# First self-attention taken by pairs of units, with transposes in the scores' own PSUM banks

## The chip, the cores and the metric

The kernel runs on the eight cores of one Trainium2 chip. Each core works on two of the sixteen batch elements with all the weights and exchanges nothing with the others. The metric is the device time of the slowest core in microseconds.

## The reference

The network has one self-attention layer of its own kind, two cross-attention layers and an MLP. The change touches the first of these alone (`z` is the input, `u` the context, B = 16, 128 channels, 256 positions; positions below 128 use the first weight set, the others the second):

```python
h = einsum('od,bdl->bol', Wq_list[i], z[:, :, s:e]) + einsum('od,bdl->bol', Wi_list[i], u[:, :, s:e])
q, k, v = split(concat(chunks), 3, axis=1)              # 16 heads of 64
score = einsum('bndi,bndj->bnij', q + r_w_bias, k) * SCALE
prob = softmax(score, axis=-1)
attn_vec = einsum('bnij,bndj->bndi', prob, v)
x = layer_norm(einsum('od,bol->bdl', Wo, attn_vec) + bo + z)
...
x = x + cross_attention(layer_norm(x), ctx)             # twice, 16 heads of 128
x = x + gelu(layer_norm(x) @ w_fc1 + b_fc1) @ w_fc2 + b_fc2
```

All of it is float32. To multiply in float32 accuracy on TensorE's fast format (fp32r), a weight is split into a high and a low part, and a product is three matmuls (high x low, low x high, high x high).

## The kernel before, in words

Every engine has its instruction stream written by hand, and waits on counting semaphores. The first attention runs over 16 units `s`: a unit is a pair of heads `p = s // 2` (halves A and B, 64 channels each) for one batch element `b = s % 2`. A unit has these steps:

- `scores0` (TensorE, L1017): twelve fp32r matmuls of 64 rows, A and B side by side in the array, into bank 2 (A) and bank 3 (B).
- VectorE takes the two maxima (L833), ScalarE four exponentials with their sums (L606), VectorE the reciprocals (L844) and the scaled A half (L848), POOL the scaled B half (L477), which waits for VectorE's.
- `transposes0` (TensorE, L1032): four transposes of A into bank 4, four of B into bank 5; VectorE copies bank 4 out (`pt_a`, L764), ScalarE bank 5 (`pt_b`, L556).
- `weighted0` (L1047): probabilities times values into bank 6; `av_high` (ScalarE, L561) and `av_low` (VectorE, L759) split the result; `out_product0` adds the output projection into bank 7, once for a pair.

Between these steps TensorE does projections into banks 0 and 1 (`project`, L163 to L165): `q0` and `k0` of coming pairs, eight `v0` jobs of values, and at the end the first jobs of the cross attention (`FILL`). ScalarE and VectorE empty them (`evac`).

Weights come as pieces of 128x1024 through four raw buffers filled from SP's queue. ScalarE makes the high part of a piece (`split`, L516), VectorE and POOL share the low part (L729: 448 columns, L441: 576; the first two `v0` pieces are VectorE's alone). SP may load a piece when the one four places before it has been split.

The order is fixed by tables: `SPLIT_SELF` and `SPLIT_LATE` say at which unit a piece is split, `SELF_STEPS` which projections belong to a unit, `SHIFT_STEP` and `CONTEXT_STEP` when the value biases are stored and when the context is split. TensorE goes through the units one by one: the scores of unit `s` wait for the exponentials of unit `s - 1`, because both use banks 2 and 3. In the same step it does the transposes of unit `s - 1`, and in every second step the weighted values of the two units of the pair `p - 2`, and its output product. The transposed probabilities have four buffers for each half.

## Time and profile before

| | us |
|---|---|
| three runs | 254.40, 254.65, 254.85 (median 254.65) |
| profiled execution: own time | 254.37 |
| profiled execution: span of the slowest core (4) | 252.5 |
| spans of the eight cores | 250.5 to 252.5 |
| granted TensorE clock, mean of each core | 0.999 to 1.000 |

| engine | busy us | share of the span |
|---|---|---|
| PE (TensorE matmul) | 243.2 | 96% |
| ACT (ScalarE) | 186.7 | 74% |
| DVE (VectorE) | 175.1 | 69% |
| POOL (GpSimd) | 100.6 | 40% |

The times in the views are from the start of the span of the slowest core. A row of the timeline gives start, duration, engine, line, operation, output and inputs, shapes and count; in brackets stands the engine's idle time before it, and what ended it. Matmuls overlap in the array, so their durations add up to more than the time that passes: their starts are what to read. The first projections begin at about 5 us, the first scores at 16.0; the bridge to the first cross-attention layer begins at about 99.

### The profile page before, as it was taken

To read this page: it belongs to the slowest core of one execution; us is meant where nothing else is said; L and a number is where in the kernel's file an instruction comes from. 1 tells how busy PE (TensorE), PEld (TensorE's weight loads), DVE (VectorE), ACT (ScalarE), POOL (GpSimd) and SP (SyncE) were. 2 spreads that over 40 slices of the span, in tenths; PEclk is the share of its full clock that TensorE was granted. 3 is DMA by queue.
4 is the path that set the end of the run, shared out by engine and by line. 5 is a ranking of instruction groups with operands and counts; after the bars stand their busy time and mean duration, and the time that the engine had idled before them with its cause. 6 is when DMAs were issued, how large, how long until landed. Compare 5 with 4: busy or idle time off the path is not lost.

```text
span 252.5 us, 5656 instructions; the slowest of 8 cores (250.5 to 252.5 us)
## 1 busy us (share of the span) xinstructions
PE 243.2 (96%) x1952; PEld 220.7 (87%) x1952; DVE 175.1 (69%) x381; ACT 186.7 (74%) x489; POOL 100.6 (40%) x108
## 2 busy tenths in 40 slices
PE   6999899999999999999999999999999999998895
PEld 6786879787877878789899999999999999998895
DVE  1268697878578986558766776976965699965641
ACT  3269887797678986664887878976778899964490
POOL 0004672334234444423483344642268365720010
DMA  6962537624020242062394624377444267800001
GB/s 150 285 238 104 166 129 141 162 76 165 1 87 0 86 164 90 8 243 85 109 228 165 169 90 160 105 208 95 140 169 164 88 190 209 62 3 1 0 3 42
DMA packets 10075, 30.17 MB, mean 119 GB/s; under 512 B 1120, under 2 KB 2880, under 8 KB 10048
## 3 DMA queue, kind: packets, MB, share of 16 engines
q1 hardware_dynamic: 9616, 28.25, 38.7%
q10 hardware_dynamic: 432, 1.57, 2.9%
q8 instruction: 16, 0.26, 0.4%
q14 instruction: 11, 0.09, 0.1%
HBM read 29.54 MB, written 0.28 MB: 118 GB/s over the span
## 4 chain that ended last, share of the span: by engine, by line
PE 74%; ACT 9%; DVE 8%; DMA 4%; issue 3%; SPq 1%; POOL 0%; DVEq 0%; ACTq 0%
PE bank L163 15%; PE bank L165 13%; PE bank L164 13%; PE bank L1047 6%; PE bank L1177 5%; PE bank L1092 5%; PE bank L1017 5%; PE bank L1032 4%; DMA raw<-in_w 4%; PE bank L1083 3%; DVE short_lo L729 2%; ACT pB L606 1%; ACT pA L606 1%; ACT short_hi L516 1%; ACT v_sb L667 1%
## 5 line engine op out<-in xcount | busy, mean ns | idle before, releaser
L441 POOL TENSOR_TENSOR short_lo<-raw,short_hi 128x576 fp32r<-128x576 f32 (+1 forms) x28 | 37.5, 1339 | 33.3 <-ACT short_hi L516 32.9
L477 POOL TENSOR_TENSOR pB<-pB,rsumB 128x512 f32<-128x512 f32 x16 | 17.4, 1089 | 56.7 <-DVE pA L848 56.7
L516 ACT ACTIVATE short_hi<-raw 128x1024 fp32r<-128x1024 f32 x30 | 31.9, 1064 | 1.4 <-DMA raw<-in_w 1.4
L729 DVE TENSOR_TENSOR short_lo<-raw,short_hi 128x448 fp32r<-128x448 f32 (+2 forms) x30 | 29.6, 987 | 3.8 <-ACT short_hi L516 3.8
L464 POOL TENSOR_TENSOR v_sb<-v_sb,c_rsum 128x256 f32<-128x256 f32 x32 | 19.6, 611 | 31.8 <-DVE c_rsum L813 31.8
L667 ACT ACTIVATE v_sb<-bank,c_nmax 128x129 f32<-128x129 f32 x64 | 23.0, 365 | 8.8 <-DVE c_nmax L907 8.3
L441 POOL TENSOR_TENSOR long_lo<-raw,long_hi 128x384 fp32r<-128x384 f32 (+1 forms) x17 | 20.5, 1203 | 7.9 <-ACT long_hi L516 7.6
L163 PE MATMUL bank<-q0h,long_hi 128*128 128x256 f32 x64 | 20.6, 321 | 0.5 <-DVE v_sb L754 0.5
L904 DVE COPY v_sb<-bank 128x256 f32<-128x256 f32 x32 | 13.6, 425 | 9.9 <-PE bank L1083 9.0
L1177 PE MATMUL bank<-k_sb,v_sb 128*128 128x129 f32 x128 | 19.9, 277 | 0.2
L1092 PE MATMUL bank<-v_sb 128*128 128x128 f32 x128 | 19.5, 274 | 0.1
L661 ACT ACTIVATE av_hi<-bank,small 128x256 fp32r<-128x256 f32 x32 | 15.2, 476 | 5.8 <-PE bank L1092 4.7
L163 PE MATMUL bank<-c_lo,short_hi 128*128 128x256 f32 x64 | 19.3, 301 | 0.0
L543 ACT ACTIVATE k_sb<-bank,small 128x256 f32<-128x256 f32 x32 | 13.4, 474 | 7.7 <-PE bank L165 7.4
L163 PE MATMUL bank<-short_lo,c_hi 128*128 128x256 f32 x64 | 18.4, 288 | 0.3 <-DVE short_lo L729 0.3
L163 PE MATMUL bank<-long_lo,av_hi 128*128 128x256 f32 x64 | 18.3, 286 | 0.4 <-DVE av_lo L805 0.4
L805 DVE SCALAR_TENSOR_TENSOR av_lo<-bank,small,av_hi 128x256 fp32r<-128x256 f32 x32 | 15.4, 480 | 4.3 <-ACT av_hi L661 3.8
L516 ACT ACTIVATE long_hi<-raw 128x1024 fp32r<-128x1024 f32 x17 | 18.0, 1061 | 0.0
L164 PE MATMUL bank<-c_hi,short_lo 128*128 128x256 f32 x64 | 18.0, 281 | 0.0
L606 ACT ACTIVATE pA<-bank,nmaxA 128x256 f32<-128x256 f32 x32 | 14.8, 471 | 4.3 <-DVE nmaxA L833 4.2
L164 PE MATMUL bank<-q0h,long_lo 128*128 128x256 f32 x64 | 18.0, 281 | 0.0
L165 PE MATMUL bank<-c_hi,short_hi 128*128 128x256 f32 x64 | 18.0, 281 | 0.0
(166 smaller groups left out, 861.0 us busy)
## 6 DMA issues: line engine op xcount, KB each, us to landing
raw<-in_w SPq DMA_DIRECT2D x47, 512.0 KB, 3.6
v_sb<-in_w_halves SPq DMA_DIRECT2D x4, 256.0 KB, 7.7
v_sb<-shift_dram ACTq DMA_DIRECT2D x2, 512.0 KB, 5.0
u_raw<-in_out_biases SPq DMA_DIRECT2D x6, 128.0 KB, 8.5
shift<-shift_dram SPq DMA_DIRECT2D x1, 512.0 KB, 7.2
shift<-shift_dram ACTq DMA_DIRECT2D x1, 512.0 KB, 8.0
X<-in_x SPq DMA_DIRECT2D x1, 256.0 KB, 3.1
u_raw<-in_u SPq DMA_DIRECT2D x1, 256.0 KB, 6.1
```

The costliest lines, as they stand in the source:

```text
L163: pe.matmul(out, w_hi, m_lo, start=start, stop=False, skip_group_check=skip)
L164: pe.matmul(out, w_lo, m_hi, start=False, stop=False, skip_group_check=skip)
L165: return pe.matmul(out, w_hi, m_hi, start=False, stop=stop, skip_group_check=skip)
L441: pool.tensor_tensor(lo[:, cut], raw_of(piece)[:, cut], hi[:, cut].bitcast(F32), ALU.subtract).then_inc(split_lo_pool, 1)
L464: pool.tensor_tensor(cp[i][:, :, 0:P], cp[i][:, :, 0:P], factor, ALU.mult).then_inc(norm_done, 1)
L477: pool.tensor_tensor(probs[1][b][:], probs[1][b][:], factor, ALU.mult).then_inc(normB_done, 1)
L516: act.activation(hi[:, cut], raw_of(piece)[:, cut], ACT.Copy).then_inc(split_hi_act, 1)
L606: ins = act.activation(probs[x][b][:, it, :], SB[x][:, L * it:L * it + L], ACT.Exp, bias=nmax[x][:, b, it:it + 1], accum_out=sums[x][:, b, ...
L667: ins = act.activation(cp[u % 3][:, b, :], SB[u % 2][:, 256 * b:256 * b + P + 1], ACT.Exp, bias=c_nmax[:, u % 3, b:b + 1], accum_out=c_sum ...
L729: dve.tensor_tensor(lo[:, cut], raw_of(piece)[:, cut], hi[:, cut].bitcast(F32), ALU.subtract).then_inc(split_lo_dve, 1)
L1092: ins = pe.matmul(weighted(u)[:, P * b:P * b + P], v_sb[:, b, P * (h - 3):P * (h - 3) + P], cpT[u % 2][:, b, :], start=True, stop=True)
L1177: ins = pe.matmul(SB[u % 2][:, 256 * b:256 * b + P + 1], q_sb[u % 2][:, b, :], k_sb[:, h - 1, b, :], start=True, stop=True)
```

## The change

A pair of units becomes the step. TensorE computes the scores of both units one after the other: the even one into banks 2 and 3, the odd one into banks 4 and 5 (`pair_bank`). The transposes of a unit go into its own scores' banks, once the exponentials have read them. In a pair `p` TensorE does: both scores (in pair 0 two value projections between), the weighted values of pair `p - 1`, two projections (`inner`), both transposes, more projections (`outer`), the output product of pair `p - 1`. VectorE takes all four maxima, then both norms, then the rest; ScalarE both exponentials, then the rest. The transposed probabilities have two buffers for each half instead of four. The pieces are split at other places, early, in the middle, late or last in a pair; POOL does the early and middle pieces ahead of its two norms. The context's DMA moves from after the shift and bias loads of unit 6 to the beginning of pair 1. Arithmetic and instruction counts stay.

```diff
-SPLIT_LATE = {1: [("wo0",)]}
-SPLIT_SELF = {0: [("v0", 0, 1)], 1: [("qk", 2)], 2: [("qk", 3)], 3: [("v0", 1, 0)], 4: [("qk", 4)], 6: [("qk", 5)],
-              7: [("v0", 1, 1)], 8: [("qk", 6)], 10: [("qk", 7)], 12: [("kv", 0, 0)], 13: [("kv", 0, 1)], 14: [("kv", 0, 2)],
-              15: [("kv", 0, 3)]}
+SPLIT_SELF = [([("v0", 0, 1)], [("qk", 2)], [], [("wo0",)]), ([("qk", 3)], [], [("v0", 1, 0)], []),
+              ([], [("qk", 4)], [("v0", 1, 1)], []), ([], [("qk", 5)], [], []), ([], [("qk", 6)], [("qk", 7)], []),
+              ([], [], [("kv", 0, 0)], []), ([], [("kv", 0, 1)], [("kv", 0, 2)], []), ([], [("kv", 0, 3)], [], [])]
...
+SELF_JOBS = [([("v0", 0, 0, 0), ("v0", 0, 0, 1)], [("v0", 0, 1, 0), ("v0", 0, 1, 1)], [("k0", 2)]),
+             ([], [("q0", 2), ("k0", 3)], []),
+             ([], [("q0", 3), ("v0", 1, 0, 0)], [("k0", 4), ("v0", 1, 0, 1)]),
+             ([], [("q0", 4), ("v0", 1, 1, 0)], [("k0", 5)]),
+             ([], [("q0", 5), ("v0", 1, 1, 1)], [("k0", 6)]),
+             ([], [("q0", 6), ("k0", 7)], []),
+             ([], [("q0", 7), FILL[0][0]], []),
+             ([], [FILL[0][1], FILL[0][2]], [])]
...
-        probsT = [[sb(f"pT{x}{i}", [P, 2, L]) for i in range(4)] for x in "AB"]
+        probsT = [[sb(f"pT{x}{i}", [P, 2, L]) for i in range(2)] for x in "AB"]
...
+        def pair_bank(s, x):
+            return (SB, TB)[s % 2][x]
...
         # SP
+                if p == 1:
+                    sp.dma_start(c_raw[:], d["ctxT"]).then_inc(ctx_in, 16)
+                load(sum(len(part) for part in SPLIT_SELF[p]))
...
         # POOL
+            for p, (early, middle, late, last) in enumerate(SPLIT_SELF):
+                for piece in early + middle:
+                    split(piece)
+                for b in range(B):
...
+                    pool.tensor_tensor(probs[1][b][:], probs[1][b][:], factor, ALU.mult).then_inc(normB_done, 1)
+                for piece in late + last:
+                    split(piece)
...
         # ScalarE
+            for p in range(PAIRS):
+                (early, middle, late, last), (between, inner, outer) = SPLIT_SELF[p], SELF_JOBS[p]
+                for piece in early + (middle if p else []):
+                    split(piece)
+                if p == CONTEXT_PAIR:
+                    act.wait_ge(ctx_in, 16)
+                    act.activation(c_hi[:], c_raw[:], ACT.Copy).then_inc(c_hi_ready, 1)
+                exps0(2 * p)
+                for job in between:
+                    evac(job)
+                for piece in middle if p == 0 else []:
+                    split(piece)
+                exps0(2 * p + 1)
+                evac(inner[0])
+                if p:
+                    av_high(p - 1)
+                evac(inner[1])
+                pt_b(2 * p)
+                for piece in late:
+                    split(piece)
+                pt_b(2 * p + 1)
+                for piece in last:
+                    split(piece)
+                for job in outer:
+                    evac(job)
...
         # VectorE
+            for p in range(PAIRS):
+                (early, middle, late, last), (_, inner, outer) = SPLIT_SELF[p], SELF_JOBS[p]
+                maxima0(2 * p)
...
+                maxima0(2 * p + 1)
+                if p:
+                    for piece in early:
+                        split(piece)
+                norm0(2 * p)
+                for piece in middle:
+                    split(piece)
...
+                norm0(2 * p + 1)
+                evac(inner[0])
+                if p:
+                    av_low(p - 1)
+                pt_a(2 * p)
+                pt_a(2 * p + 1)
+                evac(inner[1])
+                for piece in late + last:
+                    split(piece)
+                for job in outer:
+                    evac(job)
...
         # TensorE
             def scores0(s):
-                if s:
-                    pe.wait_ge(exp0_done, 2 * s)
+                wait(pe, ptA_ready, s - 1)
+                wait(pe, ptB_ready, s - 1)
...
+            for p, (between, inner, outer) in enumerate(SELF_JOBS):
+                scores0(2 * p)
+                for job in between:
+                    project(job)
+                scores0(2 * p + 1)
+                if p:
+                    weighted0(2 * p - 2)
+                    weighted0(2 * p - 1)
...
+                for job in inner:
+                    project(job)
+                transposes0(2 * p)
+                transposes0(2 * p + 1)
+                for job in outer if p > 1 else []:
+                    project(job)
+                if p:
+                    out_product0(p - 1)
+                for job in outer if p <= 1 else []:
+                    project(job)
```

(`SPLIT_SELF` has for each pair the pieces early, middle, late and last; `SELF_JOBS` the projections between the scores, inner and outer.)

How this moves instructions is shown at three places. The first is TensorE in the middle of the first attention: before, the second half of pair 2 and the beginning of pair 3 (L1017 scores, L1032 transposes, L163 the first matmul of a projection or output product; `k0l`, `q0h` are low and high parts, `pA0` a probability tile).

```order
L1017 MATMUL bank2<-k0l0,q0h0 128x256 [waits exp0_done,k0_lo_ready,q0_ready]
L1017 MATMUL bank3<-k0l0,q0h0 128x256
...
L163 MATMUL bank1<-z_lo,short_hi0 128x256 [waits v0_ready,split_lo_pool,split_lo_dve]
...
L1032 MATMUL bank4<-small,pA0 128x128 [waits ptA_ready,normA_done]
L1032 MATMUL bank4<-small,pA0 128x128 x3
L1032 MATMUL bank5<-small,pB0 128x128 [waits ptB_ready,normB_done]
L1032 MATMUL bank5<-small,pB0 128x128 x3
L163 MATMUL bank7<-av_lo,long_hi0 128x512 [waits split_lo_pool,split_lo_dve,av0_lo_ready]
...
L1017 MATMUL bank2<-k0l1,q0h1 128x256 [waits exp0_done,k0_lo_ready,q0_ready]
```

And of the changed kernel pair 3 (its L1045 and L1055 are scores and transposes, L1070 the weighted values, L161 a projection):

```order
L1045 MATMUL bank2<-k0l1,q0h1 128x256 [waits ptA_ready,ptB_ready,k0_lo_ready,q0_ready]
...
L1045 MATMUL bank4<-k0l1,q0h1 128x256 [waits ptA_ready,ptB_ready,k0_lo_ready,q0_ready]
...
L1070 MATMUL bank6<-pTA0,v0_sb 64x256 [waits ptB_ready,av0_lo_ready,ptA_ready,v0_ready]
...
L161 MATMUL bank1<-z_lo,short_hi0 128x256 [waits k0_lo_ready,split_lo_pool,split_lo_dve]
...
L161 MATMUL bank0<-short_lo1,z_hi 128x512 [waits v0_ready,split_lo_pool,split_lo_dve]
...
L1055 MATMUL bank2<-small,pA0 128x128 [waits normA_done]
...
L1055 MATMUL bank3<-small,pB0 128x128 [waits normB_done]
...
L1055 MATMUL bank4<-small,pA1 128x128 [waits normA_done]
...
L1055 MATMUL bank5<-small,pB1 128x128 [waits normB_done]
```

The second scores have moved from behind a projection and transposes to directly behind the first, in banks 4 and 5. The scores wait for copies of transposed probabilities instead of exponentials, and the transposes for the norms alone.

The second place is VectorE in pair 3, before (unit 6; L764 `pt_a`, L833 maxima, L743 the k evacuation, L729 a split, L759 `av_low`, L844 and L848 the norm):

```order
L764 COPY pTA0<-bank4 128x512
L833 TENSOR_REDUCE nmaxA<-bank2 128x2
L833 TENSOR_REDUCE nmaxB<-bank3 128x2
L743 SCALAR_TENSOR_TENSOR k0l0<-bank0,k0h0 128x512
L729 TENSOR_TENSOR short_lo4<-raw2,short_hi4 128x448
L759 TENSOR_TENSOR av_lo<-bank6,av_hi 128x512
L844 RECIPROCAL rsumA<-sumsA 128x2
L844 RECIPROCAL rsumB<-sumsB 128x2
L848 TENSOR_SCALAR pA0<-pA0,rsumA 128x256 x2
```

and in the changed kernel (both units; L841 maxima, L849 and L853 the norm, L741 a split, L751 the q evacuation, L771 `av_low`, L776 `pt_a`):

```order
L841 TENSOR_REDUCE nmaxB<-bank3 128x2
L841 TENSOR_REDUCE nmaxA<-bank4 128x2
L841 TENSOR_REDUCE nmaxB<-bank5 128x2
L849 RECIPROCAL rsumA<-sumsA 128x2
L849 RECIPROCAL rsumB<-sumsB 128x2
L853 TENSOR_SCALAR pA0<-pA0,rsumA 128x256 x2
L741 TENSOR_TENSOR short_lo2<-raw0,short_hi2 128x448
...
L853 TENSOR_SCALAR pA1<-pA1,rsumA 128x256 x2
L751 SCALAR_TENSOR_TENSOR q0l0<-bank1,small,q0h0 128x512
L771 TENSOR_TENSOR av_lo<-bank6,av_hi 128x512
L776 COPY pTA0<-bank2 128x512
L776 COPY pTA1<-bank4 128x512
```

The split has moved from between maxima and norm of one unit to between the norms of two, and evacuation, `av_low` and both copies stand behind the second norm.

The third place is POOL at the beginning of the first attention, before (L477 the norm of the B half, L441 its part of a split):

```order
L477 TENSOR_TENSOR pB0<-pB0,rsumB 128x512
L441 TENSOR_TENSOR short_lo2<-raw2,short_hi2 128x576
L477 TENSOR_TENSOR pB1<-pB1,rsumB 128x512
L441 TENSOR_TENSOR long_lo0<-raw3,long_hi0 128x576
L441 TENSOR_TENSOR short_lo3<-raw0,short_hi3 128x576
```

and in the changed kernel (L481 and L444):

```order
L444 TENSOR_TENSOR short_lo2<-raw2,short_hi2 128x576
L481 TENSOR_TENSOR pB0<-pB0,rsumB 128x512
L481 TENSOR_TENSOR pB1<-pB1,rsumB 128x512
L444 TENSOR_TENSOR long_lo0<-raw3,long_hi0 128x576
L444 TENSOR_TENSOR short_lo3<-raw0,short_hi3 128x576
```

The split of the first qk piece has moved from between the two norms of pair 0 to ahead of both.

## Rows read from the trace of the kernel before

**Rows 1.** Page, part 1: busy us, share of the span, instructions.

```profile
PE 243.2 (96%) x1952; PEld 220.7 (87%) x1952; DVE 175.1 (69%) x381; ACT 186.7 (74%) x489; POOL 100.6 (40%) x108
```

**Rows 2.** Timeline of PE, 14 to 50 us: start, duration, what, idle before.

```profile
20.49 0.39 PE L1017 MATMUL bank<-k0l,q0h 64*128 64x256 f32 x2 [0.57 <-ACT pB L606]
...
25.71 0.35 PE L163 MATMUL bank<-z_lo,short_hi 128*128 128x256 f32 x1 [0.41 <-ACT v_sb L535]
...
31.11 0.39 PE L1017 MATMUL bank<-k0l,q0h 64*128 64x256 f32 x2 [0.33 <-ACT pB L606]
...
34.98 0.39 PE L1017 MATMUL bank<-k0l,q0h 64*128 64x256 f32 x2 [0.40 <-ACT pB L606]
```

**Rows 3.** Timeline of PE, 45.5 to 57 us: pair 3, the first of each group.

```profile
45.80 0.39 PE L1017 MATMUL bank<-k0l,q0h 64*128 64x256 f32 x2
46.02 0.28 PE L1017 MATMUL bank<-k0h,q0l 64*128 64x256 f32 x2
46.14 0.28 PE L1017 MATMUL bank<-k0h,q0h 64*128 64x256 f32 x2
...
46.70 0.43 PE L1047 MATMUL bank<-pTA,v_sb 128*64 128x256 f32 x1
...
48.58 0.50 PE L163 MATMUL bank<-short_lo,z_hi 128*128 128x512 f32 x1
...
50.08 0.60 PE L1032 MATMUL bank<-small,pA 128*128 128x128 f32 x4
...
50.87 0.36 PE L163 MATMUL bank<-z_lo,short_hi 128*128 128x256 f32 x1
...
52.48 0.39 PE L1017 MATMUL bank<-k0l,q0h 64*128 64x256 f32 x2
...
53.38 0.39 PE L163 MATMUL bank<-z_lo,short_hi 128*128 128x256 f32 x1
...
55.71 0.48 PE L163 MATMUL bank<-av_lo,long_hi 128*128 128x512 f32 x1
...
56.59 0.39 PE L1017 MATMUL bank<-k0l,q0h 64*128 64x256 f32 x2
```

**Rows 4.** Timeline of PE, 82.5 to 84 us: transposes, then scores.

```profile
83.08 0.60 PE L1032 MATMUL bank<-small,pB 128*128 128x128 f32 x4
83.80 0.39 PE L1017 MATMUL bank<-k0l,q0h 64*128 64x256 f32 x2
```

**Rows 5.** Timelines of ACT, DVE and POOL, 81 to 86 us: steps of a unit.

```profile
81.72 0.47 ACT L606 ACTIVATE pA<-bank,nmaxA 128x256 f32<-128x256 f32 x1
...
83.43 0.23 ACT L606 ACTIVATION_READ_ACCUMULATOR pB<-bank,nmaxB 128x1 f32 x1
...
83.77 0.60 DVE L848 TENSOR_SCALAR pA<-pA,rsumA 128x256 f32<-128x256 f32 x2
...
84.50 1.04 POOL L477 TENSOR_TENSOR pB<-pB,rsumB 128x512 f32<-128x512 f32 x1 [2.26 <-DVE pA L848]
...
84.88 0.68 DVE L833 TENSOR_REDUCE nmaxA<-bank 128x2 f32<-128x512 f32 x1
...
85.73 0.47 ACT L606 ACTIVATE pA<-bank,nmaxA 128x256 f32<-128x256 f32 x1
```

**Rows 6.** Timelines of POOL and DVE, 14 to 38 and 177 to 182 us.

```profile
22.35 1.42 POOL L441 TENSOR_TENSOR short_lo<-raw,short_hi 128x576 fp32r<-128x576 f32 x1
...
22.68 1.57 DVE L729 TENSOR_TENSOR short_lo<-raw,short_hi 128x448 fp32r<-128x448 f32 x1
...
180.01 0.54 DVE L787 TENSOR_SCALAR q0h<-bank,small 128x256 fp32r<-128x256 f32 x1
...
180.28 1.44 POOL L441 TENSOR_TENSOR short_lo<-raw,short_hi 128x576 fp32r<-128x576 f32 x1 [6.18 <-ACT short_hi L516]
```

**Rows 7.** Timeline of ACT, 76 to 79 us, and page, part 6: DMA issues to landing.

```profile
77.83 0.64 ACT L616 ACTIVATE c_hi<-c_raw 128x512 fp32r<-128x512 f32 x1
...
raw<-in_w SPq DMA_DIRECT2D x47, 512.0 KB, 3.6
```

More of the change, by code:

```diff
@@ L69 @@
 STEPS = H + 4
-RING = SPLIT_AHEAD + in_steps({s: SPLIT_SELF.get(s, []) + SPLIT_LATE.get(s, []) for s in range(UNITS)}, UNITS) + SPLIT_BRIDGE
+RING = SPLIT_AHEAD + [piece for parts in SPLIT_SELF for part in parts for piece in part] + SPLIT_BRIDGE
 RING += in_steps(SPLIT_CROSS[0], STEPS) + SPLIT_BETWEEN + in_steps(SPLIT_CROSS[1], STEPS)
@@ L130, in cross_jobs @@
     return found + ([CROSS_FILL[ly][h]] if h in CROSS_FILL[ly] else [])
-JOBS = AHEAD + [job for step in SELF_STEPS for job in step] + BRIDGE
+JOBS = AHEAD + [job for parts in SELF_JOBS for part in parts for job in part] + BRIDGE
 JOBS += [job for h in range(STEPS) for job in cross_jobs(0, h)] + BETWEEN
@@ L587, in _, with exps0 @@
             evac(AHEAD[3])
-            for s in range(UNITS):
+            def exps0(s):
                 p, b = divmod(s, 2)
-                if p >= 1:
-                    pt_b(s - 2)
-                for job in SELF_STEPS[s - 1] if s else []:
-                    if job[0] in ("q0", "k0"):
-                        evac(job)
-                for piece in SPLIT_SELF.get(s, []):
-                    split(piece)
-                if b == 0 and p >= 2:
-                    av_high(p - 2)
                 for x in range(2):
```

125 lines of the change are left out of this document (35 added, 90 removed).

## The prediction

> **What bounds the kernel now.** I read the page first: TensorE is busy for 243.2 of the 252.5 us [rows 1]. Matmuls are pipelined, so that share does not say that TensorE is at its own pace. The timeline does. Inside one group, score matmuls of 256 columns start 0.12 us apart (46.02 and 46.14 in [rows 3]), though each is shown as 0.28 long. Whatever lies between two groups beyond such a step is a wait, or the cost of changing from one kind of work to the next.
>
> Only the first attention (from about 16 to 105 us) is touched, so I looked there for waits of TensorE. [Rows 2] has the four that the profile counts as idle: 0.57, 0.41, 0.33 and 0.40, together 1.71 us. In three of them the scores wait for the exponentials of the unit before (all units use banks 2 and 3), in one a projection waits for ScalarE to empty its bank. A wait also costs the overlap of 0.28 against 0.12, some 0.16 each, so 1.71 + 4 x 0.16 = 2.35 us; less a little for the ordinary change of work I take 2.3. After 35 us no more idle time is shown, yet [rows 4] has one wait: the last four transposes start at 83.08 and need 4 x 0.11 = 0.44, so the scores could start at 83.52 and start at 83.80, after the last exponential has ended at 83.66 (83.43 + 0.23 in [rows 5]). This occurs three times between 72 and 94 us: 0.8 us. Waits in all: 3.1 us.
>
> The rest of the stage is TensorE's own work. [Rows 3] is pair 3: scores 0.90, weighted values of two units 1.88, a value projection 1.50, transposes 0.79, a q projection 1.61, scores 0.90, a k projection with transposes 2.33, output product 0.88: 10.79 us from 45.80 to 56.59 with no wait in it.
>
> **The change part by part.** *Scores of both units next to each other.* Twelve score matmuls start in twos, six steps of 0.12 = 0.72 where the group takes 0.90: it pays 0.10 at its first step (0.22 from 45.80 to 46.02) and 0.08 at its end [rows 3]. Two groups side by side pay that once: 1.62. Transposes side by side lose a little, since those that hand over to a projection take 0.79 for 8 x 0.11 = 0.88; a projection that hands over to another takes 1.54 (2.33 - 0.79). Pair 3 becomes 1.62 + 1.88 + 1.54 + 1.50 + (0.88 + 0.79) + 1.54 + 0.88 = 10.63 instead of 10.79: 0.16 less, over eight pairs 1.3 us. Bounds: nothing (the saving at the scores does not show) and 2.0 (the transposes lose nothing).
>
> *The waits that go.* Scores of a second unit have banks 4 and 5 of their own and no longer wait for exponentials. All 3.1 us go.
>
> *The waits that come.* TensorE now does both units' transposes late in the pair, and the second unit's B half is due when TensorE has done 1.62 + 1.88 + 1.54 + 1.50 + 0.88 + 0.44 = 7.8 us (rounded down) after the pair began. When is it ready? From [rows 4, 5]: scores begin at 83.80, the first maximum at 84.88 (1.08 later), the first exponential at 85.73 (1.93 later); four exponentials take from 81.72 to 83.66, 1.94, and the next unit's can begin 1.8 after the first's (the last read begins after 1.71). So the second unit's exponentials end at 1.93 + 1.8 + 1.94 = 5.7. From there VectorE's norm runs from 83.77 to 84.37 and POOL's from 84.50 to 85.54, which is 1.9 after the exponentials; with a step to TensorE it is 5.7 + 1.9 + 0.1 = 7.7. That is 0.1 before it is due: a regular pair (3, 4, 5, 7) waits for nothing, by a hair. The split piece that VectorE now does between the two norms lies in time in which it would wait for exponentials.
>
> Four pairs are not regular. *Pair 0*: POOL now splits the first qk piece ahead of its two norms (third order listing). ScalarE has that piece's high part at about 21.7 (two exponential groups' worth of work, two evacuations and the piece itself after 17.9), and POOL's part takes 1.42, to 23.3. VectorE's part waits for POOL's as in [rows 6], where it began at 22.68 and ended at 24.25, 0.48 after POOL's: now at 23.8 or 23.9. POOL's norms follow at 24.95 and 26.0, so the last transposes start at 26.1, where TensorE's own work (scores 0.90, two value projections 3.0, scores 0.90, two more 3.0, transposes 1.3, from 16.0) has them at 25.1: 1.0 to 1.1 more. If VectorE's norm waits for POOL too, it starts at 23.3 instead of 22.3 and the last transposes at 26.95: 2.0. No row has a norm (L848) beside POOL work in this stage. The nearest rows disagree: the split, which reads and writes SBUF as the norm does, waits; a TENSOR_SCALAR that reads a bank ran its 0.54 with POOL beside it from half way on (180.01 in [rows 6]). I take 1.6, between them, and keep 1.1 and 2.0. *Pair 1* gets its maxima 0.5 late (output weights and a k evacuation stand before them on VectorE), and its exponentials end 6.05 instead of 5.7 after the scores: 0.25 to 0.5, taken as 0.4. *Pairs 2 and 6* follow a late piece (v0, kv). POOL's 1.42 of it begins 0.1 to 0.2 before the pair's scores, VectorE's part ends 0.48 after that, at 1.7 to 1.8, and the first maximum is due at 1.1. Less the 0.1 in hand that is 0.5 and 0.6. Waits that come: 1.6 + 0.4 + 0.5 + 0.6 = 3.1, between 2.2 and 4.0, and up to 0.3 more in a regular pair.
>
> The Trainium skill (SBUF — State Buffer, section Who interferes with whom) states that a tensor_scalar from SBUF to SBUF can run in a mode that needs the port pair which VectorE shares with GpSimd, and that the later of the two then waits for the whole instruction. By that rule the norm waits, pair 0 costs 2.0 and pair 1 0.5, and the sum is 0.5 us less of a gain. The trace shows such a wait for the split alone, 1.57 long.
>
> *Context and weights sooner.* They cost and bring nothing: ScalarE uses the context at 77.83 with no idle time ahead of that row [rows 7], so its landing is hidden now. The transfer moves ahead of later ring pieces on SP's queue, which land 3.6 us after issue [rows 7] and are wanted a pair later, some 10 us; with that cover gone ScalarE would be held for at most those 3.6 us, once. Half the transposed buffers: the copies of a pair must wait for the weighted values of the pair before, which TensorE has done at 3.5 us of the pair, well before the transposes.
>
> Sum: 3.1 + 1.3 - 3.1 = **1.3 us** faster. What follows hangs on TensorE and moves along. The profiled execution took 254.37, 0.28 under the median of 254.65; from the median the forecast is 253.3.
>
> **The rivals.** *Hardly any wait comes* (0.15): the late maxima stay hidden and pair 0 costs its lower bound. For it: what is in hand in every regular pair. The gain is 3.1 + 1.3 - 1.1 = 3.3, or 4.4 with no wait at all: 250.3 to 251.4, up to 252.5 with a part of it.
>
> *Norms wait behind POOL everywhere* (0.21), as the split does in [rows 6]: 2.0 and 0.5 in pairs 0 and 1, 1.1 in pairs 2 and 6, and some 0.1 in each of six pairs whose second norm meets POOL's first. 3.1 + 1.3 - (2.5 + 1.1 + 0.6) = 0.2, so 254.45: no change. The same time comes if the side-by-side scores save nothing. The skill's rule above speaks for this rival.
>
> *The second unit ends every pair* (0.22), the slower side: both units' maxima, exponentials, norms and copies now lie between one set of scores and the transposes, where before TensorE had another unit's scores and projections between the steps. If a maximum, a norm or a copy comes 0.4 later than I sum, each of eight pairs waits 0.3: 2.4 us lost against 1.3 gained, 255.75. The point from which it decides is 7.8 + 0.16 us for the last transposes: beyond that a pair is longer than now. For it: only 0.1 is in hand, and one VectorE split held up by POOL costs more than that. Against: POOL's norm takes 1.04 where nothing disturbs it.
>
> *That the change does nothing* would need the scores to go on waiting; the first order listing shows that their wait for exponentials is gone.
>
> **How the numbers follow.** My forecast has 0.42 and is 252.5 to 254.1. A measurement here can tell about 0.2%, 0.5 us. Faster: 0.42 + 0.15 = 0.57. Same: 0.21. Slower: 0.22. The range leaves out 0.1 at either end: it cuts the first rival at 251.3 and the slower case at 255.7.
>
> **What would show it.** Right: no wait of scores for exponentials, two score groups in about 1.62, pair 3 from scores to scores in 10.5 to 10.8, the last transposes of unit 1 at 26 to 27 us. Wrong: transposes that wait for POOL's norm in pairs 3, 4, 5 and 7 by over 0.3, or scores that wait for a copy.

## The result and the profile after

The changed kernel took 252.82 us in the median of six runs, the one before 254.75 beside it. Some runs are slow, with a lower granted clock on some cores (0.82 to 0.89 in two of these six), and ratios go by the others. The ratio here is 0.9898 (0.9857 to 0.994); two later comparisons gave 0.9959 (0.9918 to 1.0) and 0.9923 (0.9894 to 0.9952). It is faster, by 0.4 to 1.0%, though one of the three intervals reaches 1.0. The forecast was 253.3 us, 1.3 us less; the two medians lie 1.9 apart. The profiled execution took 252.12, its span is 250.2 (core 3). The page, part 1, of the changed kernel:

```profile
PE 241.1 (96%) x1952; PEld 220.6 (88%) x1952; DVE 176.4 (70%) x381; ACT 187.0 (75%) x489; POOL 103.0 (41%) x108
```

TensorE has 2.1 us less than in [rows 1], POOL 2.4 more for the same instructions. Two marks cut out the part that the change touches, the first scores and the matmul of the mean behind the last output product. On the profiled core of the kernel before (timeline of PE, core 4):

```profile
16.00 0.39 PE L1017 MATMUL bank<-k0l,q0h 64*128 64x256 f32 x2
...
108.45 0.59 PE L1149 MATMUL bank<-X,mean_w 128*128 128x512 f32 x1
```

and of the changed kernel (core 3):

```profile
15.62 0.39 PE L1045 MATMUL bank<-k0l,q0h 64*128 64x256 f32 x2
...
106.07 1.13 PE L1171 MATMUL bank<-X,mean_w 128*128 128x512 f32 x2 [0.61 <-DVE X L895]
```

Between the marks 92.45 has become 90.45: **2.0 us** less. The 0.38 by which the first scores came sooner is no part of the change: on the eight cores of one execution they start anywhere from 13.4 to 15.6. What follows the mean matmul takes 144.1 to 144.2 in both.

What TensorE waits for (the list of waits, PE, changed kernel: us in total, times, longest; lines outside the first attention left out):

```profile
PE bank L1055 <- POOL pB L481: 2.0, 4, 0.7
...
PE bank L1171 <- DVE X L895: 0.6, 1, 0.6
```

No wait of scores for exponentials is left ([rows 2] had three). The transposes (L1055) wait for POOL's norm instead, four times, and the mean matmul waits for VectorE's addition to X, which it did not before. Pair 3 has no wait; the first matmul of each group on PE, to set against [rows 3]:

```profile
49.78 0.39 PE L1045 MATMUL bank<-k0l,q0h 64*128 64x256 f32 x2
...
51.41 0.43 PE L1070 MATMUL bank<-pTA,v_sb 128*64 128x256 f32 x1
...
53.29 0.39 PE L161 MATMUL bank<-z_lo,short_hi 128*128 128x256 f32 x1
...
54.83 0.40 PE L161 MATMUL bank<-short_lo,z_hi 128*128 128x512 f32 x1
...
56.22 0.60 PE L1055 MATMUL bank<-small,pA 128*128 128x128 f32 x4
...
57.88 0.36 PE L161 MATMUL bank<-z_lo,short_hi 128*128 128x256 f32 x1
...
59.40 0.40 PE L161 MATMUL bank<-av_lo,long_hi 128*128 128x512 f32 x1
...
60.20 0.39 PE L1045 MATMUL bank<-k0l,q0h 64*128 64x256 f32 x2
```

1.63 + 1.88 + 1.54 + 1.39 + 1.66 + 1.52 + 0.80 = 10.42, where the prediction had 1.62 + 1.88 + 1.54 + 1.50 + 1.67 + 1.54 + 0.88 = 10.63 and the kernel before 10.79. It lies under the 10.5 to 10.8 that the prediction named as its sign. The form of the array (rows times columns in use) stands in each row: scores are `64*128`, weighted values `128*64`, all else `128*128`. A pair of the kernel before passes five borders between forms (into and out of each scores group, out of the values), one of the changed kernel three; counted over the whole stretch it is 43 and 26. Two borders less are worth 0.37 here, 0.18 each.

Where the time was given back. The transposes of pair 0 with what feeds them (timelines of PE, POOL and DVE, changed kernel):

```profile
23.29 0.60 PE L1055 MATMUL bank<-small,pA 128*128 128x128 f32 x4
24.62 0.66 PE L1055 MATMUL bank<-small,pB 128*128 128x128 f32 x4 [0.73 <-POOL pB L481]
25.11 0.60 PE L1055 MATMUL bank<-small,pA 128*128 128x128 f32 x4
26.21 0.65 PE L1055 MATMUL bank<-small,pB 128*128 128x128 f32 x4 [0.50 <-POOL pB L481]
26.62 0.36 PE L161 MATMUL bank<-z_lo,short_hi 128*128 128x256 f32 x1
...
21.29 1.43 POOL L444 TENSOR_TENSOR short_lo<-raw,short_hi 128x576 fp32r<-128x576 f32 x1 [20.17 <-ACT short_hi L520]
23.28 1.28 POOL L481 TENSOR_TENSOR pB<-pB,rsumB 128x512 f32<-128x512 f32 x1 [0.56 <-DVE pA L853]
...
21.88 1.25 DVE L853 TENSOR_SCALAR pA<-pA,rsumA 128x256 f32<-128x256 f32 x2
```

They take 3.33 where pair 3's take 1.66: 1.67 of waiting. VectorE's norm, 0.60 for its two instructions in [rows 5], takes 1.25 beside POOL's split. By the same sum pair 1 waits 0.23, pair 2 0.51, pair 6 0.71, pairs 3, 4, 5 and 7 nothing. Behind the last pair (DVE, POOL):

```profile
103.50 1.86 DVE L741 TENSOR_TENSOR long_lo<-raw,long_hi 128x448 fp32r<-128x448 f32 x1
105.28 0.74 DVE L895 SCALAR_TENSOR_TENSOR X<-bank,small,X 128x512 f32<-128x512 f32 x1
...
103.35 1.52 POOL L444 TENSOR_TENSOR long_lo<-raw,long_hi 128x576 fp32r<-128x576 f32 x1 [2.56 <-ACT long_hi L520]
```

A split that meets POOL's share of the same piece takes 1.86, and the addition stands behind it: the projection ahead of the mean matmul takes 2.16 to the next start (103.91 to 106.07) where 1.40 would do (102.20 to 103.60 on core 0 of the run with the addition first below), 0.76. Given back in all: 1.67 + 0.23 + 0.51 + 0.71 + 0.76 = 3.9. So 2.0 + 3.9 = 5.9 went.

### The profile page after: what moved, and what is told of

It reads as the page before. It is cut to its first block, busy times and chain, and to the rows that moved or that the text cites. A ratio compares the mean times of both kernels' runs of the same rounds, so it can differ in the third digit from the quotient of the medians.

```text
span 250.2 us, 5643 instructions; the slowest of 8 cores (248.0 to 250.2 us)
## 1 busy us (share of the span) xinstructions
PE 241.1 (96%) x1952; PEld 220.6 (88%) x1952; DVE 176.4 (70%) x381; ACT 187.0 (75%) x489; POOL 103.0 (41%) x108
## 4 chain that ended last, share of the span: by engine, by line
PE 67%; DVE 15%; ACT 9%; issue 4%; POOL 2%; DMA 2%; SPq 0%; DVEq 0%; ACTq 0%; POOLq 0%
PE bank L161 13%; PE bank L163 12%; PE bank L162 12%; PE bank L1199 5%; PE bank L1115 5%; PE bank L979 3%; DVE short_lo L741 3%; PE bank L1045 3%; PE bank L1070 3%; PE bank L1055 3%; PE bank L1106 3%; ACT pB L602 3%; ACT pA L602 2%; DVE pA L853 2%; DMA v_sb<-in_w_halves 2%
## 5 line engine op out<-in xcount | busy, mean ns | idle before, releaser
L444 POOL TENSOR_TENSOR short_lo<-raw,short_hi 128x576 fp32r<-128x576 f32 (+1 forms) x28 | 37.9, 1355 | 61.5 <-ACT short_hi L520 61.3
L741 DVE TENSOR_TENSOR short_lo<-raw,short_hi 128x448 fp32r<-128x448 f32 (+2 forms) x30 | 28.6, 954 | 2.1 <-ACT short_hi L520 1.9
L481 POOL TENSOR_TENSOR pB<-pB,rsumB 128x512 f32<-128x512 f32 x16 | 18.4, 1152 | 20.0 <-DVE pA L853 18.3
L444 POOL TENSOR_TENSOR long_lo<-raw,long_hi 128x384 fp32r<-128x384 f32 (+1 forms) x17 | 20.5, 1208 | 11.7 <-ACT long_hi L520 11.5
L161 PE MATMUL bank<-q0h,long_hi 128*128 128x256 f32 x64 | 20.6, 322 | 0.4 <-DVE v_sb L766 0.4
L547 ACT ACTIVATE k_sb<-bank,small 128x256 f32<-128x256 f32 x32 | 13.5, 475 | 8.4 <-PE bank L163 8.1
L161 PE MATMUL bank<-c_lo,short_hi 128*128 128x256 f32 x64 | 19.1, 298 | 0.0
L161 PE MATMUL bank<-long_lo,av_hi 128*128 128x256 f32 x64 | 18.3, 286 | 0.4 <-DVE av_lo L817 0.4
L161 PE MATMUL bank<-short_lo,c_hi 128*128 128x256 f32 x64 | 18.4, 287 | 0.3 <-DVE short_lo L741 0.3
L741 DVE TENSOR_TENSOR long_lo<-raw,long_hi 128x640 fp32r<-128x640 f32 (+1 forms) x17 | 16.7, 983 | 2.6 <-ACT long_hi L520 2.6
```

What stands on the lines that cost most here:

```text
L161: pe.matmul(out, w_hi, m_lo, start=start, stop=False, skip_group_check=skip)
L444: pool.tensor_tensor(lo[:, cut], raw_of(piece)[:, cut], hi[:, cut].bitcast(F32), ALU.subtract).then_inc(split_lo_pool, 1)
L481: pool.tensor_tensor(probs[1][b][:], probs[1][b][:], factor, ALU.mult).then_inc(normB_done, 1)
L741: dve.tensor_tensor(lo[:, cut], raw_of(piece)[:, cut], hi[:, cut].bitcast(F32), ALU.subtract).then_inc(split_lo_dve, 1)
```

## The experiments

Steps on TensorE in us, medians over the eight cores of each profiled execution: from the unit 1 scores to pair 1 (marked 0), then pairs 1 to 6 from scores to scores, pair 7 with all that follows up to the mean matmul, and the whole from the first scores. The step from the first scores to those of unit 1 has no column, so the columns don't add up to the whole. The ratio is that to the kernel before.

| | 0 | 1 | 2 | 3 | 4 | 5 | 6 | 7 | whole | ratio |
|---|---|---|---|---|---|---|---|---|---|---|
| again | 8.75 | 9.26 | 12.30 | 10.42 | 10.42 | 9.03 | 9.73 | 16.70 | 90.49 | 0.9959 (0.9918 to 1.0) |
| again_beside | 8.73 | 9.26 | 12.30 | 10.42 | 10.42 | 9.03 | 9.71 | 16.70 | 90.64 | 0.9923 (0.9894 to 0.9952) |
| qk2_vector | 8.71 | 9.26 | 12.30 | 10.42 | 10.42 | 9.03 | 9.73 | 16.70 | 90.45 | 0.9941 (0.9924 to 0.9959) |
| pool_order | 9.10 | 9.21 | 12.37 | 10.42 | 10.42 | 9.03 | 9.72 | 16.70 | 90.85 | one run |
| scores_apart | 8.76 | 9.61 | 12.29 | 10.77 | 10.76 | 9.39 | 9.68 | 17.06 | 92.19 | one run |
| context_late | 8.74 | 9.26 | 12.30 | 10.42 | 10.42 | 9.03 | 9.73 | 16.70 | 90.48 | one run |
| x_add_first | 8.74 | 9.26 | 12.30 | 10.42 | 10.42 | 9.03 | 9.72 | 15.94 | 89.72 | 0.9904 (0.9872 to 0.9935) |
| late_deferred | 8.74 | 9.26 | 12.38 | 10.42 | 10.42 | 9.03 | 9.56 | 16.94 | 90.51 | 0.9928 (0.9895 to 0.9962) |
| outer_between | 8.02 | 10.69 | 12.08 | 10.41 | 10.40 | 9.01 | 9.73 | 16.71 | 90.96 | one run |
| waits_out | 8.04 | 10.68 | 12.39 | 10.41 | 10.40 | 9.01 | 9.05 | 15.94 | 89.79 | 0.9896 (0.9872 to 0.9919) |
| fitted | 8.03 | 9.77 | 12.56 | 10.41 | 10.40 | 9.01 | 9.05 | 15.94 | 89.05 | 0.9874 (0.9858 to 0.9891) |
| fitted_again | 8.00 | 9.17 | 11.96 | 10.41 | 10.40 | 9.01 | 9.05 | 15.93 | 87.85 | 0.9799 (0.9775 to 0.9823) |

**The changed kernel again**, twice, unedited.

> The changed kernel as it is, beside which the other runs are read. My account of it: against the kernel before it saves about 6 us of waits and hand-overs on TensorE (the four waits for exponentials, about 0.37 per pair in the hand-overs between groups) and gives back 3.7 (transposes of pair 0 1.6, of pair 1 0.2, of pair 2 0.5, of pair 6 0.6 to 0.7, the mean matmul behind the first attention 0.6). Expected: 252.1 to 252.6 us, ratio 0.990 (0.988 to 0.993), the same five waits within 0.2 each, and the first scores somewhere between 15.6 and 16.0 us. Rival, that the gain is a chance of the profiled run: ratio 0.996 or more, and the waits in other places.

> The changed kernel as it is once more, on the chip of the run beside it, since its two ratios to the kernel before so far, 0.9898 and 0.9959, lie apart while the steps on TensorE agree within 0.1. Theory (what the change does is the 1.9 us between the first scores and the mean matmul, 92.4 to 90.5, and the rest of the difference is when the first weights land, which moves the first scores between 13.4 and 17.7 us from core to core): the typical core again takes 90.5 within 0.1, the mean over the cores' spans is 1.5 to 2.2 us under that of the kernel before, and the ratio is 0.990 to 0.995. Rival (the kernel's gain differs from chip to chip): the steps of the pairs differ by over 0.2.

The steps repeat within 0.05 of each other, the ratios do not: 0.9959 lies outside what was expected and next to the rival's 0.996, and 90.64 lies 0.04 outside its 0.1. The first scores started between 13.5 and 16.1 us in these two executions, not between 15.6 and 16.0. The spans' mean over cores and compared runs fell from 251.23 to 249.61 and from 251.36 to 249.46, by 1.6 and 1.9. The time of the slowest core carries the start-up of that core: in the run with the context at its old place the first scores start at 13.81 on a core with a span of 248.5 and at 17.70 on one with 252.4. The step table is therefore the finer measure below.

**Scores apart.**

```diff
+                if p:
+                    weighted0(2 * p - 2)
                 scores0(2 * p + 1)
                 if p:
-                    weighted0(2 * p - 2)
                     weighted0(2 * p - 1)
```

> TensorE does the weighted values of the pair before's first unit between the two units' scores, so that scores no longer follow scores nor weighted values weighted values. Theory (a part of the gain is in hand-overs, a group being shorter by 0.05 to 0.1 us where it follows one of its own kind): two groups more per pair change kind, pair 3 (10.42 from scores to scores) takes 0.1 to 0.25 longer, if the transposes do not wait; since the second scores come 0.9 us later, the transposes of the second unit may wait as well, by up to 0.5, which the waits show apart from this. Rival (the gain is that of the waits alone, and order costs nothing): pair 3 takes 10.42 plus only what the waits of its transposes show, within 0.05.

Pair 3 took 10.77, 0.35 more, above the expected range, and its transposes do not wait (timeline of PE, core 0; they start 55.51, 55.95, 56.38, 56.82, 0.44 apart):

```profile
48.74 0.39 PE L1045 MATMUL bank<-k0l,q0h 64*128 64x256 f32 x2
...
49.65 0.43 PE L1070 MATMUL bank<-pTA,v_sb 128*64 128x256 f32 x1
...
50.67 0.39 PE L1045 MATMUL bank<-k0l,q0h 64*128 64x256 f32 x2
...
51.58 0.43 PE L1070 MATMUL bank<-pTA,v_sb 128*64 128x256 f32 x1
...
52.59 0.39 PE L161 MATMUL bank<-z_lo,short_hi 128*128 128x256 f32 x1
```

Scores are back to 0.91 (1.82 for two against 1.63), values are 1.01 and 1.01 against 1.88. The two extra borders return nearly all of the 0.37: hand-overs between forms are a part of the gain, and the rival, order costs nothing, falls. Pairs 3, 4, 5 and 7, whose transposes do not wait, pay 0.34 to 0.36, and so does pair 1, whose wait is as long as it was; in pairs 2 and 6 the two borders use up 0.36 of the waits of 0.5 and 0.7, and the steps stay.

**Projection between the transposes.**

```diff
                 transposes0(2 * p)
+                for job in outer[:1]:
+                    project(job)
                 transposes0(2 * p + 1)
-                for job in outer if p > 1 else []:
+                for job in outer[1:]:
```

(The place for pairs 0 and 1 behind the output product goes.)

> The projection that stands behind the transposes (pairs 0, 2, 3 and 4; the v0 one of pair 2 stays there) goes between the first and the second unit's transposes, which gives the second unit's norms 1.4 us more and makes two groups more change kind. Theory: the second unit's wait in pairs 0 (0.5) and 2 (0.5) goes, and the two steps shorten by 0.3 to 0.5 each; pairs 3 and 4, which have no wait to lose, take 0.05 to 0.2 longer (10.42 to 10.47 to 10.6). From the first scores to the mean matmul 90.5 becomes 89.6 to 90.1. Rival (the copies of the second unit's turned probabilities come later by as much, and the next scores wait for them): the waits move to the scores, and the steps stay within 0.1.

Pairs 3 and 4 took 10.41 and 10.40, not longer: more changes of kind inside the form `128*128` cost nothing. The price is thus one of the array's form, not of the kind of work. The Trainium skill (TensorEngine Tiling (Array Packing), section Key Properties) states that changing the tiling mode, not just the tile, drains TensorE; both runs fit that, at 0.18 a change of form and nothing without one. Pair 0 gained 0.73, pair 2 0.22, but pair 1 lost 1.43: with unit 1's transposes 1.4 us later, ScalarE's and VectorE's next splits stood behind their copies, and a projection (33.31, PE, core 6) and the transposes of pair 1 waited:

```profile
33.31 0.39 PE L161 MATMUL bank<-z_lo,short_hi 128*128 128x256 f32 x1 [0.57 <-DVE short_lo L741]
...
36.82 0.66 PE L1055 MATMUL bank<-small,pB 128*128 128x128 f32 x4 [0.50 <-POOL pB L481]
```

Neither theory had that; the sum, 90.96, is worse than the changed kernel's.

**Who holds up pair 0.** One kernel gives the qk piece 2 to VectorE alone, the other (second part of the diff) has POOL split it behind both norms:

```diff
-DVE_ALONE = [("v0", 0, 0), ("v0", 0, 1)]
+DVE_ALONE = [("v0", 0, 0), ("v0", 0, 1), ("qk", 2)]
...
-                for piece in early + middle:
+                for piece in early + (middle if p else []):
...
-                for piece in late + last:
+                for piece in ([] if p else middle) + late + last:
```

> The split of the qk piece 2 of pair 0 is done by VectorE alone, so POOL has none ahead of its first norm. Theory (POOL's split holds up VectorE's norm of unit 0 and then its own): that norm's two instructions take 0.60 us together, not 1.25; unit 0's wait at the transposes (0.73 ahead of its second half) goes to 0.1 or less, and unit 1's (0.50) stays about as it is, since VectorE's longer split, 1.2 us, lies between the two norms; the first self-attention shortens by 0.7 to 1.0 us, ratio to the kernel before 0.986 to 0.987. Rival (the exponentials of unit 0 are what the first transposes wait for): the norm gets shorter, the transposes begin no sooner, and the time stays within 0.2 us of the changed kernel's.

> In pair 0 POOL does its share of the qk piece 2 behind its two norms rather than ahead of them. The run on which VectorE took the whole piece shortened pair 0 by 0.1 only: POOL's first norm then took 1.88 us beside VectorE's split, and VectorE's second norm waited behind it. Theory (the two engines hold each other up whichever goes first, and the k projection behind the transposes needs the piece): the waits of the transposes of pair 0 fall from 1.2 us in all to between 0.5 and 0.9, but the projection behind them waits for POOL's share by as much or more; the step from the scores of unit 1 to those of pair 1 (8.8) comes out at 8.8 to 9.6. Rival (POOL's order alone is what costs): that step falls to 8.0 or less.

In the first of these VectorE's first norm took 0.62, as expected, and yet the step fell by only 0.04 (8.75 to 8.71), not 0.7 to 1.0 (DVE, then POOL, core 3):

```profile
20.95 0.62 DVE L853 TENSOR_SCALAR pA<-pA,rsumA 128x256 f32<-128x256 f32 x2
21.48 1.22 DVE L741 TENSOR_TENSOR short_lo<-raw,short_hi 128x1024 fp32r<-128x1024 f32 x1
...
22.81 1.20 DVE L853 TENSOR_SCALAR pA<-pA,rsumA 128x256 f32<-128x256 f32 x2
...
21.72 1.88 POOL L481 TENSOR_TENSOR pB<-pB,rsumB 128x512 f32<-128x512 f32 x1 [20.60 <-DVE pA L853]
```

POOL's norm began 0.24 into VectorE's split and took 1.88 instead of 1.04; VectorE's second norm then met the rest of it and took 1.20. Whoever came first was served. The time is the rival's, but its reason, the exponentials, is not: the norm began right after the reciprocals and its end was early, and what the transposes waited for was POOL's norm (0.70). With POOL's order turned, the step grew to 9.10: the projection behind the transposes started 1.40 after the last of them (27.58 after 26.18), since POOL's share of its piece ran from 26.09 to 27.49. So the norm does wait for POOL, as POOL does for it, and neither edit alone saves pair 0.

**Context at its old place.**

```diff
-                if p == 1:
-                    sp.dma_start(c_raw[:], d["ctxT"]).then_inc(ctx_in, 16)
...
                     load_out_bias(0)
+                    sp.dma_start(c_raw[:], d["ctxT"]).then_inc(ctx_in, 16)
```

> The load of the context goes back to where it stood before, behind the output bias in pair 3. Theory (the sooner context neither costs nor brings anything, since its first reader, ScalarE's copy in pair 5, comes long after it lands): the time from the first scores to the mean matmul stays at 90.5 within 0.1 and each pair's step within 0.05. Rival (with the context at its old place, the read in pair 5 or a weight piece queued behind it comes late, so that the move was needed or brings a part of the gain): the step of pair 5 or 6 grows by over 0.2.

All steps within 0.03, the whole 90.48: the sooner context brings and costs nothing.

**The addition first.**

```diff
             split(next(split_next))
-            split(next(split_next))
...
             dve.scalar_tensor_tensor(flat(X[:]), OUT[:], bo0[:, 0:1], flat(X[:]), ...)
+            split(next(split_next))
```

> Behind the first attention VectorE adds the output product to X before its share of the qo piece 0, not after it. Theory (that share, 1.86 us with its wait for POOL, delays the addition and through it the mean matmul): the addition begins at the end of the last output product, the mean matmul no longer waits (0.61 to 0 to 0.1), and the time falls by 0.4 to 0.6 us, ratio to the kernel before 0.987 to 0.989. Rival (the wait is then passed on: the V eviction or the variance is late by as much): the mean matmul comes sooner, but the stage ends within 0.2 us of where it did.

The mean matmul starts at the end of the projection ahead of it (103.60; its last matmul but one at 103.48), pair 7's step is 0.76 shorter, and what follows keeps its 144.1 us (median of the cores). The theory holds, with 0.76 instead of 0.4 to 0.6; the ratio, 0.9904, lies above the expected 0.987 to 0.989, with which its interval overlaps.

**Late pieces deferred.** VectorE does its share of the late pieces of pairs 1 and 5 between the next pair's norms.

```diff
                 norm0(2 * p)
-                for piece in middle:
+                for piece in (SPLIT_SELF[p - 1][2] if p - 1 in DEFERRED else []) + middle:
...
-                for piece in late + last:
+                for piece in ([] if p in DEFERRED else late) + last:
```

> In pairs 1 and 5 VectorE does its share of the late piece in the next pair, between that pair's two norms, and so begins the next maxima without it. Theory (VectorE's late share, 1.4 and 1.8 us with its wait for POOL, delays the maxima of pairs 2 and 6): the first maximum of pair 2 begins within 0.2 us of the last scores that it reads, the waits of the transposes in pairs 2 and 6 go from 0.5 and 0.6 to 0.2 or less, and the time falls by 0.8 to 1.2 us, ratio to the kernel before 0.985 to 0.987. Rival (ScalarE's split of the next weight piece holds up the exponentials): the maxima begin sooner, the exponentials do not, and both waits stay within 0.2 of what they were.

A miss: pair 2 no shorter, pair 6 by 0.17 in the median, pair 7 longer by 0.24. The maxima and exponentials did begin sooner, so the rival falls as well. Two splits now lie between the norms, and POOL's norm with them (DVE, core 0):

```profile
40.32 2.00 DVE L742 TENSOR_TENSOR short_lo<-raw,short_hi 128x448 fp32r<-128x448 f32 x2
```

2.00 for what takes 2 x 0.62 undisturbed puts the second norm as late as it was. On three cores (2, 4, 6) pair 6 took 9.30 and pair 7 16.71, on five 9.56 to 9.58 and 16.94 to 16.96. The rows of pair 6 show what differs (DVE, POOL; core 6, then core 0):

```profile
83.12 1.16 DVE L742 TENSOR_TENSOR short_lo<-raw,short_hi 128x448 fp32r<-128x448 f32 x2
83.35 1.82 POOL L482 TENSOR_TENSOR pB<-pB,rsumB 128x512 f32<-128x512 f32 x1 [1.19 <-DVE pA L854]
...
82.57 2.00 DVE L742 TENSOR_TENSOR short_lo<-raw,short_hi 128x448 fp32r<-128x448 f32 x2
82.80 1.29 POOL L482 TENSOR_TENSOR pB<-pB,rsumB 128x512 f32<-128x512 f32 x1 [1.19 <-DVE pA L854]
```

On the three cores both splits ran ahead of POOL's norm, which took 1.82; on the five the norm (1.28 to 1.29) came between them, and the second split took 1.46. Pair 2 goes the same way: 12.10 and 12.12 on cores 2 and 3, where both splits came first, 12.37 and 12.38 elsewhere. What decides the order is not seen: on all eight cores POOL's norm begins some 0.23 after the first split.

**Three versions against the waits.** The first has four edits: the addition first; the k projection between the transposes; qk piece 3 and the output weights exchanged in `SPLIT_SELF`; the deferral, with pair 6's middle piece behind the copies, so that one split is left between its norms.

```diff
-SPLIT_SELF = [([("v0", 0, 1)], [("qk", 2)], [], [("wo0",)]), ([("qk", 3)], [], [("v0", 1, 0)], []),
+SPLIT_SELF = [([("v0", 0, 1)], [("qk", 2)], [], [("qk", 3)]), ([("wo0",)], [], [("v0", 1, 0)], []),
...
-                for piece in middle:
+                for piece in (SPLIT_SELF[p - 1][2] if p - 1 in DEFERRED else []) + ([] if p == BEHIND else middle):
...
-                for piece in late + last:
+                for piece in (middle if p == BEHIND else []) + ([] if p in DEFERRED else late) + last:
```

> Four edits together, each against one wait: the addition to X ahead of VectorE's share of the qo piece; the projection behind the transposes between the two units' transposes; the qk piece 3 split in pair 0 and the output weights in pair 1 (the other way round in the changed kernel), since in the run with the projection between the transposes a projection of pair 1 waited 0.57 for that piece; VectorE's late pieces of pairs 1 and 5 deferred into the next pair's gap between the norms, and in pair 6 the middle piece put behind the copies, so that one split alone lies in the gap. Theory (the waits are where the rows show them, and each goes by its own edit): from the unit 1 scores to pair 1 8.0 to 8.1 (8.8 in the changed kernel), pair 1 9.0 to 9.3 (9.26), pair 2 11.8 to 11.9 (12.31), pairs 3 and 4 10.4, pair 6 9.0 to 9.2 (9.72), the wait of the mean matmul gone (0.8): from the first scores to the mean matmul 87.7 to 88.4 instead of 90.5, and 249.5 to 250.7 us, ratio to the kernel before 0.980 to 0.986. Rival (VectorE's and POOL's shared work is what fills these pairs, so that a wait taken out in one place comes back in the next): two or more of these steps stay within 0.15 of the changed kernel's, and the sum is 89 or more.

Pair 6 fell to 9.05 and the addition brought its 0.76, but pair 1 took 10.68, as in the run with the projection between the transposes, and pair 2 12.39. The whole is 89.79: over 89, as the rival had it, though pair 2 alone of the steps to be shortened stayed where it was, and pair 1 became longer. ScalarE's copy of unit 1 began 0.11 behind the scores of pair 1 (28.56, 28.45) instead of 1.32 ahead of them (26.91, 28.23), and its split, the k evacuation and VectorE's maxima came behind it; the 1.65 in the next expectation sets two executions against each other without their starts. The second version puts these ahead of that copy in pair 0 and defers in pair 5 alone.

```diff
-                pt_b(2 * p + 1)
+                if p:
+                    pt_b(2 * p + 1)
                 for piece in last:
                     split(piece)
                 for job in outer:
                     evac(job)
+                if p == 0:
+                    pt_b(1)
```

(the same on VectorE with `pt_a`.)

> The run of the four edits together lost in pair 1 what it won in pair 0: with the k projection between the transposes, the copy of unit 1's turned probabilities came 1.65 us later, and behind it ScalarE's split, the k evacuation and VectorE's share and maxima. Here in pair 0 ScalarE and VectorE do the last piece and the k evacuation ahead of the copy of unit 1, in time in which they waited for it; VectorE's deferral is kept for pair 5 alone (in pair 2 it put two splits between the norms, 2.0 us); the rest stays. Theory (each of the waits goes if the engine that feeds it has nothing queued ahead): from the unit 1 scores to pair 1 8.0 to 8.1, pair 1 9.0 to 9.3, pair 2 12.0 to 12.1, pairs 3 and 4 10.4, pair 5 9.0, pair 6 9.05, from the first scores to the mean matmul 88.0 to 88.3, 249.8 to 250.8 us, ratio to the kernel before 0.980 to 0.986. Rival (pairs 0 and 1 are bound by the sum of VectorE's, ScalarE's and POOL's work in them): pair 1 takes 9.9 or more, and the sum is 88.8 or more, no better than the edit of the addition with that of pair 5.

Pair 1 came down to 9.77 only, between the theory's 9.3 and the rival's 9.9, with scores now waiting for VectorE's copy (list of waits, PE, core 2), and pair 2 rose to 12.56, VectorE's share of the late piece having taken 1.90 behind POOL's; the whole, 89.05, is the rival's:

```profile
PE bank L1053 <- DVE pTA L781: 0.5, 1, 0.5
```

The third takes VectorE's copy ahead of the k evacuation and gives that late piece to VectorE alone.

```diff
+                if p == 0:
+                    pt_a(1)
                 for job in outer:
                     evac(job)
-                if p == 0:
-                    pt_a(1)
...
-DVE_ALONE = [("v0", 0, 0), ("v0", 0, 1)]
+DVE_ALONE = [("v0", 0, 0), ("v0", 0, 1), ("v0", 1, 0)]
```

> The run before it with two edits more, one for each of the waits that its rows still show. In it the scores of unit 1 of pair 1 waited 0.74 for VectorE's copy of the turned probabilities, which stood behind the k evacuation; and the first transposes of pair 2 waited 0.78, VectorE's share of the late piece of pair 1 having taken 1.90 behind POOL's. Here the copy goes ahead of the k evacuation, and VectorE splits that piece alone (1.22 where it did so in pair 0). Theory: pair 1 9.0 to 9.3 (9.77), pair 2 11.7 to 12.0 (12.56), the rest as in the run before; from the first scores to the mean matmul 87.7 to 88.2 (89.0), ratio to the kernel before 0.982 to 0.987. Rival (pairs 1 and 2 are bound by the sum of the side engines' work, so that the wait comes back at the next transposes): the two steps together stay within 0.3 of 22.33.

9.17, 11.96 and 87.85, as the theory had it, and the rival falls (21.13 for the two steps). VectorE did the whole late piece in 1.21 us (37.68, DVE, core 2), where its share of 448 columns had taken 1.90. It took 249.62 us in the median against 254.80, a ratio of 0.9799, below the expected 0.982 to 0.987. It is the fastest version: its interval lies below those of the changed kernel, 0.9857 to 1.0 in all. Of the first attention's waits on TensorE one is left in the list, in pair 0:

```profile
PE bank L1063 <- POOL pB L483: 0.8, 1, 0.8
```

## Why the prediction came out as it did

Transposes that pass to scores without a wait (timeline of PE, core 6 of the run with the projection between the transposes):

```profile
26.89 0.60 PE L1055 MATMUL bank<-small,pB 128*128 128x128 f32 x4
27.42 0.38 PE L1045 MATMUL bank<-k0l,q0h 64*128 64x256 f32 x2
```

- **The waits that go**, 3.1: the scores' waits are gone, but they were worth less. From the last four transposes to the scores it takes 0.53 where nothing waits and 0.72 in [rows 4]: 0.19 more, three times, where the sum took 0.27. The four waits of [rows 2] come to 0.63, 0.56, 0.40 and 0.47, read the same way against starts that wait for nothing (0.33 for scores behind a matmul of 512 columns, 0.23 for a projection behind one); the sum took 2.3. Together it is 2.6.
- **Scores side by side**, 1.3, is the term that was mis-sized. What went in all is 5.9 against the 3.1 + 1.3 = 4.4 of the sum; less 2.6 for the waits, 3.3 is left for the 17 borders between forms, 0.19 each. In pair 3, which has no wait, it is 0.37 instead of 0.16. The scores' 1.62 was right (1.63). What failed is the sum's use of old group times: the second projection stood behind weighted values and now stands behind a projection (1.39, not 1.50), and the output product stood behind transposes and now stands behind a projection (0.80, not 0.88). 3.3 lies above even the bound of 2.0.
- **Waits that come**, 3.1: pair 0 1.67 (predicted 1.6), pair 1 0.23 (0.4), pair 2 0.51 (0.5), pair 6 0.71 (0.6), regular pairs none. In sum 3.1, as forecast; for pair 0 that was luck (see the rivals).
- **What follows moves along**: missed. The mean matmul behind the stage waits for an addition that the new order puts behind a split: 0.76 in no term of the sum.
- **Context sooner, weights sooner**: nothing, shown for the context; the weights' sooner splits by themselves were not tried. With half the buffers no scores of the changed kernel wait for a copy.
- The errors of size, 2.0 more saved on borders, 0.5 less on waits and 0.8 more lost at the end, leave 2.0 instead of 1.3 us. That they largely cancel, and that the time came out in the forecast's range, is in part luck.
- **The rivals.** Norms that wait behind POOL: the mechanism is there (1.25 and 1.20 us for 0.60), in pair 0, and costs what the middle of the forecast had: VectorE's norm waited, as the upper bound has it, but lost 0.65 and not 1.0, and its split, which the norm had held back, no longer met POOL's (0.61). In the regular pairs 3, 4 and 7 the norms take 0.60 and 0.62 and lose nothing, in pair 5 the second takes 0.69, and no transposes wait. The Trainium skill (SBUF — State Buffer, section Who interferes with whom) has it so that the issue order decides who blocks; pair 0 agrees, with 1.88 for POOL's norm behind VectorE's split (the run that gives VectorE the whole piece) and 1.25 for VectorE's norm behind POOL's split (the changed kernel). A second unit that ends every pair did not come, though it is what ends pairs 2 and 6, and what ended pair 1 in two of the versions.

## What to carry to other kernels

Count the borders between array forms in a matmul stream as a cost of their own (here 0.18 us each), and put groups of one form together. Before giving an engine's wait for gone, look at what stands behind the instruction that is moved on the side engines, up to the first reader after the stage: here half of what the change lost, and every half-success of the later versions, was a copy, a split or an addition queued behind another. VectorE and POOL, sharing one piece at the same moment, took as long as one after the other: 2.01 us from 103.35 to 105.36 in the changed kernel, for parts of 1.42 and 0.62 undisturbed. VectorE alone took 1.21 for a whole piece (the third version). So a split belongs where the partner is idle, and a shared one in the critical place can cost more than giving it to one engine.

## What the runs showed of the hardware

- A change between `64*128`, `128*64` and `128*128` matmuls costs some 0.18 us on TensorE (pair 3: 10.42 with three changes, 10.77 and 10.79 with five); between projections and transposes, both `128*128`, nothing (10.41).
- VectorE and POOL hold each other up when both read and write SBUF: VectorE's norm went from 0.60 to 1.25, POOL's from 1.04 to 1.88, VectorE's share of a split from 0.62 to 1.86. Which of the two is ahead decides who waits (in the run with the late pieces deferred POOL's norm took 1.82 or 1.29, and VectorE's second split 0.62 or 1.46). VectorE's addition, which reads a bank and X, took 0.75 with POOL's split running from 101.64 to 103.17 beside it (102.40, run with the addition first), as it does alone.
- The start of the first scores differs by up to 4 us between the cores of one execution (13.81 to 17.76 in the run with the context at its old place), and the slowest core's time carries it. The ratios of the one unedited kernel ranged from 0.990 to 0.996; that this is the reason was not shown.
